# Log gates and output product in split fp32r pieces, a new tile end, and the W_in product and half-tile sums moved behind the value product

**Profiler page.** How to read it: one execution, slowest core, us unless ns; L and a number is a source line. 1 busy time by engine, 2 the same in 40 slices (tenths; PEclk the granted TensorE clock), 3 DMA queues, 4 the chain that set the end, 5 groups by cost and what they waited for, 6 DMA issues and landing times.

```text
span 2476.0 us, 47861 instructions
## 1 busy us (share of the span) xinstructions
PE 2398.0 (97%) x16047; PEld 1728.3 (70%) x16047; DVE 1953.2 (79%) x4332; ACT 1214.5 (49%) x2387; POOL 1079.2 (44%) x804
## 2 busy tenths in 40 slices
PE   3599999999999999999999999999999999999997
PEld 2377777777777777777777777777777777777775
DVE  6687787787787787787788788778778778778775
ACT  2254555555455455455455455455455545545542
POOL 1235435444444444444443543543544444444452
PEclk9799999999999999999999999999999999999998
DMA  4223223323323323322322322322322332332320
GB/s 130 26 38 44 26 38 42 25 38 42 30 35 42 32 33 41 42 23 40 42 24 39 42 25 39 42 25 38 42 25 38 42 28 36 42 31 34 41 17 9
DMA packets 44976, 91.09 MB, mean 37 GB/s; under 512 B 9044, under 2 KB 9140, under 8 KB 44952
## 3 DMA queue, kind: packets, MB, share of 16 engines
q1 hardware_dynamic: 39904, 89.20, 28.7%
q10 hardware_dynamic: 5048, 1.59, 0.3%
HBM read 57.22 MB, written 16.78 MB: 30 GB/s over the span
## 4 chain that ended last, share of the span: by engine, by line
PE 96%; DVE 3%; POOL 0%; ACT 0%; issue 0%; SPq 0%; DMA 0%; DVEq 0%; POOLq 0%
PE pair_r L692 11%; PE pair_r L694 10%; PE pair_r L693 10%; PE pair_a L707 6%; PE pair_o L713 5%; PE pair_a L850 5%; PE pair_o L894 5%; PE pair_o L901 4%; PE pair_o L720 3%; PE pair_z L820 3%; PE pair_z L826 3%; PE pair_a L728 3%; PE pair_o L867 2%; PE pair_r L728 2%; PE pair_a L680 2%; PE pair_o L869 2%
## 5 line engine op out<-in xcount | busy, mean ns | idle before, releaser
L439 POOL TENSOR_TENSOR o<-o,g_silu 128x512 f32<-128x512 f32 x64 | 101.4, 1584 | 770.7 <-ACT o_n L586 770.7
L416 POOL TENSOR_TENSOR rs_a<-var_a,minus_half 128x2 f32<-128x2 f32 x64 | 45.0, 704 | 457.4 <-DVE var_a L1075 457.4
L594 ACT ACTIVATE v_e<-pair_r,onehot_rs 128x512 f32<-128x512 f32 x256 | 155.0, 689 | 128.8 <-PE pair_a L850 128.8
L1231 DVE SCALAR_TENSOR_TENSOR kt<-e2m,fac,k_rec 128x512 f32<-128x512 f32 x64 | 109.1, 1705 | 74.4 <-POOL e2m L452 74.4
L707 PEld LDWEIGHTS pair_a<-q_t,k_t 64*128 64x128 f32 x2048 | 124.3, 187 | 53.4 <-issue 49.4
L707 PE MATMUL pair_a<-q_t,k_t 64*128 64x128 f32 x2048 | 148.7, 285 | 1.9 <-DVE pair_a L1038 1.4
L465 POOL TENSOR_TENSOR state<-state,dec 128x1280 f32<-128x1280 f32 x64 | 149.0, 2328 | 2.4 <-DVE state L1236 2.4
L421 POOL TENSOR_TENSOR state<-state,dec_first 128x1280 f32<-128x1280 f32 x64 | 149.4, 2334 | 0.3
L527 ACT CAST xhat_hi<-pair_o 128x512 fp32r<-128x512 f32 x64 | 37.4, 585 | 226.1 <-PE pair_o L680 226.1
L599 ACT COPY o_t<-pair_a 128x512 f32<-128x512 f32 x64 | 37.4, 585 | 224.2 <-PE pair_a L680 224.2
L1263 DVE TENSOR_TENSOR xn_lo<-pair_z,xn_hi 128x512 fp32r<-128x512 f32 x64 | 44.3, 692 | 125.0 <-ACT xn_hi L627 125.0
(11 more groups left out here) (370 smaller groups left out, 7535.1 us busy)
## 6 DMA issues: line engine op xcount, KB each, us to landing
ctx<-in_ctx SPq DMA_DIRECT2D x64, 512.0 KB, 3.6
xs<-in_x SPq DMA_DIRECT2D x64, 256.0 KB, 3.7
depool_last<-depool SPq DMA_DIRECT2D x64, 256.0 KB, 11.1
out<-x_late SPq DMA_DIRECT2D x64, 256.0 KB, 2.0
ctx<-in_L_xattn_W_in SPq DMA_DIRECT2D x1, 1024.0 KB, 6.6
wo_s<-in_L_ffn_Wo SPq DMA_DIRECT2D x4, 256.0 KB, 9.2
q<-in_L_ffn_Wq SPq DMA_DIRECT2D x2, 256.0 KB, 10.6
b_in_s<-in_L_xattn_b_in ACTq DMA_DIRECT2D x1, 256.0 KB
```

The source lines that it names most:

```text
L594: last = sc.mul(v_e[:, e, :], bank[3][:, :], onehot_rs[:, e:e + 1])
```

**Timings so far.**

| what | value |
|---|---|
| time, median of 3 (lowest to highest) | 2478.19 us (2476.67 to 2478.49) |
| profiled execution: its own time, its span | 2478.13 us, 2476.0 us |
| granted TensorE clock, mean | 0.99 |
| busy: TensorE, VectorE, ScalarE, GpSimd | 97%, 79%, 49%, 44% |
| chain that ended last: TensorE, VectorE | 96%, 3% |
| one tile: start of the output product to the next (1226.55 - 1189.73) | 36.82 us |

**Task.**

```python
h = einsum('bld,ed->ble', rmsnorm(layernorm(x), g_res), W_in) + b_in
x = x + h + depool(rmsnorm(ctx, g_init)[..., :512], patch_lens)
y = layernorm(x)
q1, k1, v = (y @ Wq) * scale, y @ Wk, y @ Wv
q2, k2 = (y @ Wqa @ Wqb) * scale, softmax(y @ Wka @ Wkb)
gk1 = log_sigmoid(y @ Wg1a @ Wg1b + bg1) / 16
gk2 = log_sigmoid(y @ Wg2a @ Wg2b + bg2) / 16
# chunks of 64 tokens: g = cumsum(gk), decay = exp(g_last)
#   A = tril((q * exp(g)) @ (k * exp(-g)).T);  o = A @ v + (q * exp(g)) @ S
#   S = S * decay + (k * exp(g_last - g)).T @ v
o = gla(q1, k1, v, gk1) + sum_over_experts(gla(q2 * fac, k2 * fac, v, gk2 * mask))
o = o * rsqrt(mean(o * o, per head) + eps) * norm_w
o = o * silu(y @ Wga @ Wgb)
x = x + o @ Wo
```

**Modification.** Log gates: `gate_l` is split into `gate_hi` (ScalarE) and `gate_lo` (GpSimd), and the cumulative products and the half-tile sums take both parts as fp32r. Output product: `wo` is split into `wo_hi`, `wo_lo` in the prologue, the transposed output into `o_t_hi` (ScalarE) and `o_t_lo` (VectorE). Tile end: the transposes have a new order, and the first attention product (`k2`, `q2`) and its mask run at the end of the step, ahead of the output product. The W_in product and the half-tile sums stand behind the value product, depool behind both, and then `kv`, `kvd`. The scaling with `g_init` moves from the depool result to the context. VectorE has `kt2` ahead of the depool copy, and the normalised output ahead of the state additions. Several buffers become aliases of others.

```diff
 # TensorE
+                    routed(1, pair_a).then_inc(s["o_made"], 1)
                 if live(b):
-                    at(pe, s["l_made"], b)
-                    mm(bank[0][:, :], cum_mat[:, :], gate_l[:, 0, :], start=True, stop=True).then_inc(s["gt1_made"], 1)
-                if live(c):
-                    routed(1, pair_a).then_inc(s["o_made"], 1)
-                if live(b):
-                    mm(bank[1][:, :], cum_mat2[:, :], gate_l[:, 1, :], start=True, stop=True).then_inc(s["gt2_made"], 1)
+                    at(pe, s["l_hi1_made"], b)
+                    mm(bank[0][:, :], cum_mat1[:, :], gate_hi[:, 0, :], start=True, stop=False)
+                    at(pe, s["l_hi2_made"], b)
+                    mm(bank[1][:, :], cum_mat2[:, :], gate_hi[:, 1, :], start=True, stop=False)
+                    at(pe, s["l_lo1_made"], b)
+                    mm(bank[0][:, :], cum_mat1[:, :], gate_lo[:, 0, :], start=False, stop=True).then_inc(s["gt1_made"], 1)
+                    at(pe, s["l_lo2_made"], b)
+                    mm(bank[1][:, :], cum_mat2[:, :], gate_lo[:, 1, :], start=False, stop=True).then_inc(s["gt2_made"], 1)
...
+                if live(a):
+                    at(pe, s["xhat_lo_made"], a)
+                    for k in range(KC):
+                        last = times(bank[7][:, :], xhat_hi, xhat_lo, w_in_hi, w_in_lo, k)
+                    last.then_inc(s["w_made"], 1)
                 if live(c):
                     summed(pe, c)
+                if live(b):
+                    for k in range(KC):
+                        for gate, first in ((gate_hi, True), (gate_lo, False)):
+                            mm(bank[2][:, 2 * k:2 * k + 2], gate[:, 0, k * P:(k + 1) * P], half_r[:, :],
+                               start=first, stop=not first)
+                        for gate, first in ((gate_hi, True), (gate_lo, False)):
+                            last = mm(bank[2][:, 8 + 8 * k:16 + 8 * k], gate[:, 1, k * P:(k + 1) * P],
+                                      z2_half[:, :, :].rearrange("p j e -> p (j e)"), start=first, stop=not first)
+                    last.then_inc(s["dec_made"], 1)
                 if live(a):
                     at(pe, s["dep_w_made"], a)
+                    at(pe, s["ctx_scaled"], a)
                     at(pe, s["dep_copied"], a - 1)
                     mm(bank[4][:, :], w_depool[:, :], ctx[:, pa, 0:D], start=True, stop=True).then_inc(s["dep_made"], 1)
...
-                if live(a):
-                    at(pe, s["xhat_lo_made"], a)
-                    for k in range(KC):
-                        last = times(bank[7][:, :], xhat_hi, xhat_lo, w_in_hi, w_in_lo, k)
-                    last.then_inc(s["w_made"], 1)
                 if live(c):
                     at(pe, s["dep_copied"], c + 2)
...
 # transposes: before o_n, e1p, kt1, e2p, kt2; now
+                    turn(0, kt2).then_inc(s["k2_turned"], 1)
...
+                    at(pe, s["v_copied"], b)
+                    turn(3, e1p).then_inc(s["q1_turned"], 1)
...
+                    at(pe, s["kv1_added"], b - 1)
+                    turn(5, e2p).then_inc(s["q2_turned"], 1)
...
+                    at(pe, s["state_added"], b - 1)
+                    turn(4, kt1[:, pb]).then_inc(s["k1_turned"], 1)
+                if live(c):
+                    at(pe, s["o_n_made"], c)
+                    at(pe, s["x1_made"], c + 2)
+                    turn(7, o_n).then_inc(s["o_turned"], 1)
...
+                if live(b):
+                    attention(k2_t, q2_t, True).then_inc(s["a2_made"], 1)
+                if live(c):
+                    for k in range(KC):
+                        mm(bank[2][:, :], o_t_hi[:, k, :], wo_hi[:, k, :], start=(k == 0), stop=False)
+                        mm(bank[2][:, :], o_t_hi[:, k, :], wo_lo[:, k, :], start=False, stop=False)
+                    at(pe, s["o_t_made"], c)
+                    for k in range(KC):
+                        last = mm(bank[2][:, :], o_t_lo[:, k, :], wo_hi[:, k, :], start=False, stop=(k == KC - 1))
 # VectorE
                 if live(b):
+                    at(dve, s["k2d_made"], b)
+                    at(dve, s["k2_reced"], b)
+                    at(dve, s["kv1_made"], b - 1)
+                    ve.scalar_tensor_tensor(heads(kt2[:, :]), heads(e2m[:, :]), fac[:, 0:1], over_heads(k2_rec[:, :]),
+                                            ALU.mult, ALU.mult).then_inc(s["kt2_made"], 1)
                 if live(a):
                     at(dve, s["dep_made"], a)
...
                     ve.scalar_tensor_tensor(depool[:, :], depool_last[:, :], carry_w[:, 0:1], bank[4][:, :], ALU.mult,
                                             ALU.add).then_inc(s["dep_copied"], 1)
                 if live(c):
+                    ve.tensor_tensor(heads(o_n[:, :]), heads(o[:, :]), over_heads(o_rs[:, :]),
+                                     ALU.mult).then_inc(s["o_n_made"], 1)
                     at(dve, s["kv0_made"], c)
...
                     at(dve, s["kv1_made"], c)
...
-                    ve.tensor_tensor(heads(o_n[:, :]), heads(o[:, :]), over_heads(o_rs[:, :]),
-                                     ALU.mult).then_inc(s["o_n_made"], 1)
-                if live(b):
-                    at(dve, s["k2d_made"], b)
-                    at(dve, s["k2_reced"], b)
-                    at(dve, s["kv1_made"], b - 1)
-                    ve.scalar_tensor_tensor(heads(kt2[:, :]), heads(e2m[:, :]), fac[:, 0:1], over_heads(k2_rec[:, :]),
-                                            ALU.mult, ALU.mult).then_inc(s["kt2_made"], 1)
...
+                    ve.tensor_tensor(o_t_lo[:, :, :], bank[7][:, :].rearrange("p (c t) -> p c t", c=KC),
+                                     o_t_hi[:, :, :].bitcast(F32), ALU.subtract).then_inc(s["o_t_made"], 1)
 # GpSimd
+                    g.tensor_tensor(ctx[:, pa, 0:D], ctx[:, pa, 0:D], g_init_s[:, :], ALU.mult).then_inc(s["ctx_scaled"], 1)
...
+                        g.tensor_tensor(gate_lo[:, z, :], gate_l[:, z, :], gate_hi[:, z, :].bitcast(F32),
+                                        ALU.subtract).then_inc(s[lo], 1)
...
-                    g.tensor_tensor(resid[:, :], depool[:, :], g_init_s[:, :], ALU.mult).then_inc(s["dep_scaled"], 1)
 # ScalarE
+                    sc.copy(gate_hi[:, 0, :], gate_l[:, 0, :]).then_inc(s["l_hi1_made"], 1)
+                    sc.copy(gate_hi[:, 1, :], gate_l[:, 1, :]).then_inc(s["l_hi2_made"], 1)
...
+                    sc.copy(o_t_hi[:, :, :], bank[7][:, :].rearrange("p (c t) -> p c t", c=KC)).then_inc(s["o_hi_made"], 1)
```

More of the change, by code:

```diff
@@ L40 @@
 B_COEF = math.exp(LOGP)
-WEIGHTS = 5 + 3 * KC
+WEIGHTS = 1 + 3 * KC
 SELECTED = 10
@@ L87, in xattn_ffn @@
         wq_lo, wk_lo, wv_lo, w_in_lo = (sb(n, [P, KC, D], F32R) for n in ("wq_lo", "wk_lo", "wv_lo", "w_in_lo"))
-        wo_s = sb("wo_s", [P, KC, D])
+        wo_hi, wo_lo = (sb(n, [P, KC, D], F32R) for n in ("wo_hi", "wo_lo"))
         low_hi, low_lo = (sb(n, [P, KC, 2 * P + NE], F32R) for n in ("low_hi", "low_lo"))
@@ L125, in xattn_ffn @@
         w_depool = decay_w
+        cum_mat = decay_w
         depool = sb("depool", [P, D])
@@ L135, in xattn_ffn @@
         low_tok = sb("low_tok", [P, 3 * P])
+        dist = low_tok[:, 0:P]
         up_hi = sb("up_hi", [P, 3 * P], F32R)
@@ L151, in xattn_ffn @@
         mask2 = sb("mask2", [P, 2, P])
-        cum_mat2 = sb("cum_mat2", [P, P])
-        z2_half = sb("z2_half", [P, 2, NE])
+        cum_mat1 = sb("cum_mat1", [P, P], F32R)
+        cum_mat2 = sb("cum_mat2", [P, P], F32R)
+        half_r = sb("half_r", [P, 2], F32R)
+        z2_half = sb("z2_half", [P, 2, NE], F32R)
         q1 = sb("q1", [P, D])
@@ L159, in xattn_ffn @@
         gate_l = sb("gate_l", [P, 2, D])
-        sig = sb("sig", [P, D])
+        gate_hi, gate_lo = (sb(n, [P, 2, D], F32R) for n in ("gate_hi", "gate_lo"))
+        sig = q2
         g_silu = sb("g_silu", [P, 2, D])
@@ L167, in xattn_ffn @@
         e1m = sb("e1m", [P, D])
+        resid = e1m
         e2p = sb("e2p", [P, D])
@@ L174, in xattn_ffn @@
         q1_t = sb("q1_t", [P, PAIRS, P])
-        k1_t = sb("k1_t", [P, PAIRS, P])
+        k1_t = k1[:, :].rearrange("p (a t) -> p a t", a=PAIRS)
         q2_t = sb("q2_t", [P, PAIRS, P])
-        k2_t = sb("k2_t", [P, PAIRS, P])
+        k2_t = k2_exp[:, :].rearrange("p (a t) -> p a t", a=PAIRS)
         att1 = sb("att1", [P, 2, PAIRS, P])
@@ L184, in xattn_ffn @@
         o_rs = sb("o_rs", [P, H])
-        o_n = sb("o_n", [P, D])
+        o_n = q1
         o_sq = o_n
-        o_t = sb("o_t", [P, KC, P])
         ctx_bin = o_n[:, :].bitcast(BF16)
-        ones, mean_of, mean_of_q = mask2[:, 0, :], mask2[:, 1, :], cum_mat2[:, :]
+        ones, mean_of, mean_of_q = mask2[:, 0, :], mask2[:, 1, :], dist[:, :]
         lens_rows = in_past[:, :].bitcast(I32)
@@ L204, in xattn_ffn @@
         hi_no = scratch[1][:, 3, 0:NCOL]
-        w_stage = [[sig, q2, q1, k1], [x1, e1p, e1m, e2p], [o, resid, q1_t[:, :, :].rearrange("p a t -> p (a t)"), k2_exp]]
```

(152 more changed lines are left out.)

47 lines of the change are left out of this document (11 added, 36 removed).

**Estimate beforehand.** TensorE was taken to bound the kernel (96% of the chain). Waits of 3.6 us, plus 0.2 for the GpSimd remainder, minus 1.9 of work: about +1.8 us a tile, +115 over 64 tiles, 2590 us, range 2535 to 2640.

**Effect.** The edit cost 2.8% of the run time.

| | before | after |
|---|---|---|
| time, median | 2477.43 us (four runs) | 2545.93 us (2544.52 to 2548.91, four runs) |
| profiled span | 2476.0 us | 2543.9 us |
| one steady tile, by VectorE's gate instruction in neighbouring tiles | 36.82 us | 37.80 to 38.04, mean 37.91 |
| TensorE busy, share of its span | 2398.0 us, 97% | 2327.6 us, 91% |

The ratio is 1.0279, interval 1.0261 to 1.0297: slower by 68.5 us, some 1.09 us a tile. TensorE is busy for 70 us less and the kernel still takes longer, so the added time is waiting. The page of the kernel after says so in its share of the chain and in one group (line, engine, operation, tile, count; busy time, mean in ns; idle time just before, and what ended it).

A forecast was written before the change was run, and what follows sets the result against it.

The forecast's parts named there:

- Slower, by waits on `kt2` and the depool copy: TensorE, behind the state products, waits for single-buffered kt2, then the depool copy queued behind it on VectorE; slower: chance 0.88.
- Work removed, 1.9 us a tile: TensorE: gate pieces 1.15 instead of 2.1 us, output pieces 3.0 instead of 3.44, two fewer changes of kind; 1.9 us less.
- the sums even: Half-tile sums on TensorE: twice the products in as many passes, so no change in time.
- The wait behind the state products, 3.6 us a tile: TensorE waits for kt2, depool copy, normalised output, state additions and x1; counted as 3.9 or 3.0 us, summed as 3.6.
- 2.2 us for all that comes behind `kt2`: Part of TensorE's wait behind the state products: 2.2 us besides kt2's own time, with the short product and few transposes between.
- The GpSimd remainder, 0.2 us: The second gate remainder, made by GpSimd, may add 0.2 us a tile.
- The way to the other side: kt2 at 0.75 us, half-tile sums at half cost: 2.9 us of work against 3.0 of waits; near 2475. Faster 0.09, same 0.03.

**Why the prediction was right, and where its sizes were off.**

**The main cause.** TensorE's new order makes the kernel slower. The products that read `kt2` and `v_e` now run late, straight ahead of the short dense state product and the transposes. Both tiles have one buffer, so VectorE can only then write `kt2`, with the depool copy queued behind it, and ScalarE only then write `v_e`. TensorE waits 1.61 us a tile ahead of the dense state product, until the depool copy has freed the PSUM bank that the two share, and loses some 0.7 more in that product and the transposes. With the old order put back and all else of the change kept, the kernel took 2423.0 us instead of 2545.9: the order costs 123 us. All else of the change together (split gates, split output product, new tile end, VectorE's order) saves 54 us against 2477.4. The difference is the 68.5 us measured. The new order alone, on the kernel before, took 2625.0 us.

**Slower, by waits on `kt2` and the depool copy: right.** The prediction named the single buffer of `kt2`, VectorE's order and the dense state product as the place of the wait, and the trace after shows 99.9 us there in 62 tiles. With the depool copy put ahead of `kt2` this wait was gone, but the kernel still took 2512.7 us, only 33 less, since TensorE then waited 0.50 us for `kt2` and 0.99 for `v_e`: `v_e` (2.42 us on ScalarE) ends almost as late. The prediction had not named that second wait; it would not have changed the sum, as it lies inside the first.

**Work removed, 1.9 us a tile: right in size.** Between like points of the two chains, the cumulative products with the expert products around them shrank by 0.82 us, the output product by 0.48 (2.96 against 3.44), W_in by 0.21, the half-tile sums by 0.20, the low product by 0.20; depool and state products grew by 0.12. That is 1.8. The prediction had the sums even, and the split by itself left them so: with the old order put back they took 1.87 us against 1.88, and 1.68 only behind W_in.

**The wait behind the state products, 3.6 us a tile: too large; 2.3 measured.** From the end of the state products (1226.04) to the end of the last transpose (1231.58) TensorE took 5.54 us, for 0.61 + 6 x 0.44 = 3.25 of work, by the chain of the kernel before (dense state product, then one of the transposes):

```profile
1221.82 0.61 PE pair_o L862 x16
...
1224.80 0.44 PE pair_r L680 x4
```

This is the mis-sized term. `kt2` was put at about 1.4, between the 1.74 of the kernel before and 0.75, and took 0.75. The normalised output took 0.6 of VectorE's time, not 0.89. That is 0.94 of the 1.3. The rest lies in the prediction's 2.2 us for all that comes behind `kt2`; it does not say which transposes it let fit in, so this part stays open.

**The GpSimd remainder, 0.2 us: wrong way, larger.** The prediction added 0.2 us for a wait for the second gate remainder, which GpSimd makes. TensorE's weight load of the last gate piece does sit idle 0.27 us for it, but a longer wait follows at once and hides this. While GpSimd computes the remainders, VectorE's 128x128 product for the depool weights takes 0.90 us on average instead of 0.28, in all four kernels with the split gates. Before, and after, with GpSimd's row:

```profile
1209.84 0.28 DVE L1161 TENSOR_TENSOR decay_w<-decay_w,in_past 128x128 f32<-128x128 f32 x1
...
1212.76 0.91 DVE L1200 TENSOR_TENSOR decay_w<-decay_w,in_past 128x128 f32<-128x128 f32 x1
...
1212.24 2.56 POOL L458 TENSOR_TENSOR gate_lo<-gate_l,gate_hi 128x512 fp32r<-128x512 f32 x2 [3.96 <-ACT gate_hi L604]
```

The expert sums behind it start later, and the shorter gate products give them 0.8 us less cover. So the value product waits 0.32 us for them and loses 0.28 more in its first pieces: 0.6 in all. This is read from the rows; no run took the remainders away from GpSimd.

Put together: -1.8 + 2.3 + 0.6 is +1.1 us a tile, where +1.8 was forecast. 62 to 64 tiles make about 68 us. The forecast's own sums slip twice by 0.1: the parts that it lists as removed make 1.8, not 1.9, and 3.6 + 0.2 - 1.9 is 1.9, not 1.8; its terms put right would give +2.0 a tile, some 2605 us. The errors of 1.3 down and 0.4 up partly cancelled, so the time fell inside the range, near its lower end. That is in part luck: with the 0.2 us of the remainder as forecast it would have been about 2520 us, an estimate from -1.8 + 2.3 + 0.2 = 0.7 us a tile, and that is below the range of 2535 to 2640.

**The way to the other side**, an unchanged time near 2475 us, asked for a `kt2` of 0.75 us and half-tile sums at half price. The first came true, the second did not: the sums took 1.68 against 1.88 us.

**What to carry to other kernels.**

Before products are reordered on a saturated engine, ask which single-buffered tiles they read, and who may write these only afterwards; the work that stands between the reading product and the first product that needs the new tile must be as long as that writer and all that is queued behind it. Here W_in (2.97 us) and the sums (1.9 us) were that cover. If one such wait is taken away, look for the next that ends just behind it: two engines waited for the same event, and the cure of one gave 33 us of 123.

**What the runs showed of the hardware.**

VectorE instructions with two operands in SBUF take much longer where GpSimd is already at work: `kt2` 1.71 us on average in the kernel before, 0.75 in the changed kernel, where GpSimd is idle then; the normalised output 1.68 on average with the old order put back, where GpSimd's residual addition starts just ahead of it (1237.69 against 1237.80). In the changed kernel the two overlap as well, but VectorE starts first (1227.49 against 1227.65): it takes 0.69, and GpSimd's addition takes 1.65 on average instead of 1.27. The Trainium skill, "SBUF — State Buffer", section "Who interferes with whom", says that a VectorE instruction with two SBUF inputs contends with a GpSimd one that reads SBUF, and that the order of issue decides which of the two blocks. These rows agree: the one that starts later is the longer one, by somewhat less than the other still had to run.

TensorE's granted clock can fall without an idle row: with the depool copy ahead of `kt2` and the sums moved behind the dense state product (2499.1 us) it fell to 0.51, the level of 1.2 GHz, after some 4 us without a product of 512 columns, in 48 of 61 tiles, and the transposes that followed took 1.06 us instead of 0.60. With only the new order on the kernel before (2625.0 us) it fell to 0.50 in 18 of 61 tiles, behind the state products and a wait of 1.84 us. In the same stretch of the changed kernel, and with the old order put back into it, it was 1.00.

One float32 product of 128x512 costs 0.86 us on the chain (two records of 0.43), one fp32r piece 0.23: a ratio of 3.7. So three fp32r pieces beat one float32 product by little (12 pieces 2.96 us, 4 products 3.44), and two pieces beat it by far. The Trainium skill, "FP8 and Floating Point Precision", section "TensorE Precision Notes", has true FP32 as four passes through the array. The ratio of 3.7 is near to that; the trace shows two records for such a product, and no run here counts passes.
